# Filler matmuls kept in a running account, and head-masked queries written by ScalarE, in a fused GRU, attention and mixture kernel

**Trace summary.** How to read it: one execution, slowest core, us unless ns; L and a number is a source line. 1 busy time by engine, 2 the same in 40 slices (tenths; PEclk the granted TensorE clock), 3 DMA queues, 4 the chain that set the end, 5 groups by cost and what they waited for, 6 DMA issues and landing times.

```text
span 740.0 us, 15011 instructions
## 1 busy us (share of the span) xinstructions
PE 699.2 (94%) x5159; PEld 602.1 (81%) x5159; DVE 340.9 (46%) x2036; ACT 301.6 (41%) x1417; POOL 110.5 (15%) x80
## 2 busy tenths in 40 slices
PE   8999999999999998999999999999999999797986
PEld 6778888798878987898878989798878988475765
DVE  2444644464544543354454545454454444442423
ACT  1323332454434442444434543454434524343642
POOL 2000030303030300203030111102030120304100
PEclk9999999799987997589986999699987978897997
DMA  7000000000000000000000000000000000000000
GB/s 276 2 1 1 1 3 1 1 1 1 5 1 1 1 2 8 1 1 2 1 4 2 1 2 6 0 1 2 1 5 1 1 1 5 0 1 2 5 1 4
DMA packets 2097, 6.62 MB, mean 9 GB/s; under 512 B 352, under 2 KB 1376, under 8 KB 1760
## 3 DMA queue, kind: packets, MB, share of 16 engines
q1 hardware_dynamic: 2016, 5.61, 2.0%
HBM read 5.09 MB, written 0.52 MB: 8 GB/s over the span
## 4 chain that ended last, share of the span: by engine, by line
PE 87%; DVE 5%; ACT 4%; issue 3%; POOL 1%; DVEq 0%; POOLq 0%
PE b L268 32%; PE bk_r L268 26%; PE bk_h L268 17%; PE bk_z L268 9%; PE b L272 4%; DVE run L688 1%; ACT L632 1%; DVE h L713 1%; POOL r_h L1051 1%; DVE ao_m L898 1%; ACT p_e L600 1%; DVE new L710 1%; ACT p_t L610 1%; ACT th L548 0%; ACT gf L632 0%
## 5 line engine op out<-in xcount | busy, mean ns | idle before, releaser
L268 PE MATMUL bk_h<-idle 128*128 128x384 bf16 (+8 forms) x543 | 122.2, 328 | 3.1 <-POOLq L1066 1.4
L268 PE MATMUL bk_r<-idle 128*128 128x384 bf16 (+6 forms) x562 | 117.7, 317 | 1.1 <-DVE idle L995 1.1
L710 DVE SCALAR_TENSOR_TENSOR new<-tz,th 128x4 f32<-128x4 f32 x256 | 44.0, 172 | 143.5 <-ACT th L548 143.0
L541 ACT ACTIVATE tr<-bk_r 128x4 f32<-128x4 f32 x256 | 44.4, 174 | 153.5 <-PE bk_r L268 151.6
L268 PE MATMUL bk_r<-kept,u_half 128*128 128x4 f32 x510 | 98.1, 263 | 7.4 <-DVE kept L705 4.8
L268 PEld LDWEIGHTS bk_r<-new,u_half 128*128 128x128 f32 x510 | 84.0, 204 | 22.1 <-DVE new L710 3.4
L268 PE MATMUL bk_z<-h,u_half 128*128 128x4 f32 x512 | 98.3, 262 | 3.1 <-DVE h L713 3.1
L698 DVE SCALAR_TENSOR_TENSOR g_in<-tr,h 128x4 f32<-128x4 f32 x256 | 46.0, 180 | 116.7 <-ACT tr L541 115.1
L268 PEld LDWEIGHTS bk_h<-g_in,u_half 128*128 128x128 f32 x512 | 83.4, 203 | 18.4 <-issue 3.4
L548 ACT ACTIVATE th<-bk_h 128x4 f32<-128x4 f32 x256 | 44.3, 173 | 126.7 <-PE bk_h L268 124.8
L268 PEld LDWEIGHTS bk_r<-kept,u_half 128*128 128x128 f32 x510 | 82.7, 204 | 10.1 <-DVE kept L705 6.2
(11 more groups left out here) (196 smaller groups left out, 1098.5 us busy)
## 6 DMA issues: line engine op xcount, KB each, us to landing
ffn_sb<-ffn SPq DMA_DIRECT2D x1, 1986.0 KB, 13.5
mix_sb<-mix SPq DMA_DIRECT2D x1, 1416.0 KB, 9.2
rec_sb<-rec SPq DMA_DIRECT2D x1, 576.0 KB, 3.3
x_sb<-xT SPq DMA_DIRECT2D x1, 512.0 KB, 6.3
out<-fin SPq DMA_DIRECT2D x8, 64.0 KB, 1.6
cst_sb<-cst SPq DMA_DIRECT2D x1, 462.0 KB, 5.4
vec_sb<-vec SPq DMA_DIRECT2D x1, 16.5 KB, 3.2
```

Of the source, the lines that this page charges most:

```text
L268: return pe.matmul(o, w, r, start=start, stop=stop, skip_group_check=True)
L541: act.activation(tr[:, t % 2, :], at(bk_r, t), ACT.Tanh, scale=0.5).then_inc(R["r_act"], 1)
L710: dve.scalar_tensor_tensor(new[:, nxt, :], tz[:, t % 2, :], 1.0, th[:, t % 2, :], ALU.add, ALU.mult).then_inc(R["new_ready"], 1)
```

**Timings so far.**

| what | value |
|---|---|
| timed executions | 741.92, 790.89, 792.54 us |
| median | 790.89 us |
| span of the profiled execution | 740.0 us |
| TensorE matmul busy | 699.2 us (94%) |
| TensorE weight load busy | 602.1 us (81%) |
| VectorE busy | 340.9 us (46%) |
| ScalarE busy | 301.6 us (41%) |
| GpSimd busy | 110.5 us (15%) |
| chain that ended last | TensorE 87%, VectorE 5%, ScalarE 4%, issue 3%, GpSimd 1% |
| mean granted TensorE clock | 0.905 |

**Task.**

```python
def step(h, xs):                       # GRU, 256 steps in sequence
    xzt, xrt, xht = xs
    z = jax.nn.sigmoid(xzt + h @ U_z + vz)
    r = jax.nn.sigmoid(xrt + h @ U_r + vr)
    hh = jnp.tanh(xht + r * h @ U + vh)
    h_new = (1.0 - z) * h + z * hh
    return (h_new, h_new)
...
q = _rms(heads(wq), qn_w)              # 16 heads of 8
k = _rms(heads(wk), kn_w)
scores = jnp.einsum('bhqd,bhkd->bhqk', q, k) * HD ** (-0.5)
scores = jnp.where(causal[None, None], scores, -jnp.inf)
attn = jax.nn.softmax(scores, axis=-1)
ao = jnp.einsum('bhqk,bhkd->bhqd', attn, v)
```

**Modification.**

`keep_clock` no longer sets its count to zero at the end of a half step. It takes the wanted number off and carries what was streamed beyond it, up to 1,700 columns, into the next half steps. The wanted number is 850 in every chunk, where it was 1,000 in the first two and 1,150 in the others. The masked queries, four GpSimd multiplications on a copy that ScalarE made, become 16 ScalarE writes, one for each head, straight from the PSUM bank that holds the transposed queries. They are issued two at a time over eight half steps, from step 21.7 on, after the last score matmul of the tile before; GpSimd's four operations, ScalarE's copy and TensorE's wait for them go.

```diff
-        WINDOW, WINDOW_BOTH = 1000, 1150
+        WINDOW, CARRY = 850, 1700
...
                 while streamed[0] < window[0]:
                     n = min(3 * P, window[0] - streamed[0])
                     mm(bk[:, P:P + n], idle[:, 0:P], idle[:, 0:n], start=False)
-                streamed[0] = 0
+                streamed[0] = min(streamed[0] - window[0], CARRY)
...
             def gru(advance, c, R, before):
-                streamed[0] = 0
                 for t in range(TC):
...
                     if m == 0:
                         pe.wait_ge(S["kc_ready"], 1)
-                    if m % 2 == 0:
-                        pe.wait_ge(S["qm_ready"], m // 2 + 1)
...
             def one_pass(c, R, before, nk):
                 if nk:
-                    window[0] = WINDOW_BOTH
                     gru(pacer(part1(c - 1), attention(c - 2, nk), mixture()), c, R, before)
...
-            def part1(i):
+            def part1(i, after_scores=True):
...
-                yield 21.3
-                act.wait_ge(S["qt_ps"], 1)
-                act.copy(q_f[:, :, :], b0[:, P:2 * P].rearrange("p (b t) -> p b t", b=B)).then_inc(S["qf_ready"], 1)
+                for h in range(HEADS):
+                    yield 21.7 + h // 4 + 0.6 * (h % 4 // 2)
+                    if h == 0:
+                        act.wait_ge(S["qt_ps"], 1)
+                        if after_scores:
+                            act.wait_ge(S["sc_ps"], 2 * G)
+                    act.activation(q_m[:, :, h, :], b0[:, P:2 * P].rearrange("p (b t) -> p b t", b=B), ACT.Copy,
+                                   scale=part("cst", "head_f", h, 1)).then_inc(S["qm_ready"], 1)
...
-            def heads_of_q():
-
-                for h in range(0, HEADS, HG):
-                    pool.tensor_tensor(q_m[:, :, h:h + HG, :], bcast(q_f[:, :, :], 2, [P, B, HG, TC]),
-                                       part("cst", "head_f", h, HG).unsqueeze(1).unsqueeze(3)
-                                       .to_broadcast([P, B, HG, TC]), ALU.mult).then_inc(S["qm_ready"], 1)
```

More of the change, by code:

```diff
@@ L121, in build @@
         q_n, q_s, k_n = sb("q_n", P), sb("q_s", P), sb("k_n", P)
-        v_n, k_f, q_f = sb("v_n", P), sb("k_f", P), sb("q_f", B, TC)
+        v_n, k_f = sb("v_n", P), sb("k_f", P)
         q_m = sb("q_m", B, HEADS, TC)
@@ L162, in build @@
             sh_ready up_ps ge_ready shd_ps dn_ps acc_ready x2_ready ms_ready r1_ready hn_ready hn_ps hnf_ready qkv_ps
-            sq_ready ssh_ready rh_ready qn_ready qs_ready kn_ready qt_ps kt_ps qm_ready qf_ready kf_ready vn_ready kc_ready vc_ready
+            sq_ready ssh_ready rh_ready qn_ready qs_ready kn_ready qt_ps kt_ps qm_ready kf_ready vn_ready kc_ready vc_ready
             sc_ps nmax_ready pe_ready pt_ps pt_ready pv_ps inv_ready aom_ready ao_ps aof_ready wo_ps x3_ready
@@ L666, in one_pass @@
                 else:
-                    gru(pacer(part1(0)) if before else pacer(), c, R, before)
+                    gru(pacer(part1(0, after_scores=False)) if before else pacer(), c, R, before)
             chunks(act, "act", one_pass)
@@ L1087, in _ @@
                     sigmoid_e()
-                    heads_of_q()
                     part1()
```

**Estimate beforehand.** The prediction took the GRU recurrence, with TensorE's work beyond its waiting time, as the bound. From the profiled 740 us, 740 - 8 - 15 + 8 = 725 us; with part of the timed surplus kept, 735 us, range 700 to 790 us.

**Effect.** Change in run time: +29.6%.

The changed kernel took 966.46 us (median of four executions, 957.52 to 987.46). The kernel before, timed beside it, took 741.92 to 792.54 us. The ratio is 1.296, with a 95% interval of 1.289 to 1.304: 30% slower. It compares the faster executions of each kernel, which for the kernel before lie at 742 us and not at 791 us.

What follows compares the result with a forecast made beforehand.

Steps and rivals of the forecast that it cites:

- 113 us at the half clock: Over all slices from 129.5 to 610.5 us, some 113 us at 1.2 GHz, 62 half steps of about 1.82 us.
- What bounds the kernel: The GRU recurrence, TensorE to ScalarE to VectorE and back, lengthened by TensorE work beyond that loop's waiting time.
- The small filler matmuls behind real work: At full clock, 76 half steps with about 1,056 columns of real work lose a 94-column matmul: 76 x 0.11 = 8 us.
- The saving at the half clock: At 1.2 GHz, the account removes half of the filler in 62 half steps: 62 x 0.25 = 15 us saved.
- ScalarE's writes, 8 us: 16 added ScalarE writes per tile fit badly ahead of the second tanh: 1 us for each of 8 tiles, 8 us added.
- GpSimd's part off the path: GpSimd's work on the masked queries was off the path, so taking it away yields nothing.
- The way to the other side: 850 columns lose the clock within chunks or after handover; half of 384 attention half steps take 1.3 us; 865 us; slower 0.18.

**Why the prediction was wrong.**

The measured cause is TensorE's clock. The profiled execution spent 768 of 955.6 us at 1.2 GHz after the change and 141 of 740.0 us before, and both halves of the new account do it. With ScalarE's writes alone, and the account as before, the kernel took 702.31 to 754.35 us. Lowering the number to 850 on top of that, without carry, made it 870.75 to 883.36 us; the carry on top of it, with the old numbers and a reset at each chunk, 825.77 to 868.24 us; both, 953.85 to 965.45 us; and without the reset, the change itself, 957.52 to 987.46 us.

The step that failed: the prediction took 113 us at the half clock as given and only asked what less filler saves there (15 us). The filler was what ended these stretches. In the kernel before, nine filler matmuls in a row, issued for a table load on ScalarE (2.93 us at 315 us), stand in each of the six attention chunks of the loop where the clock went from 0.50 to 1.00: it rose within the nine or up to 1.1 us behind them. The carry books the dense matmuls ahead of that point against them, and four were left (1.26 us); the clock rose with the four in three of the six chunks after the change, and in two of them with the count also reset at each chunk. With these columns then exempted from the carry, eight stood there, the clock rose with them in all six, and the time fell from 953.85 and 965.45 us to 867.81 and 903.04 us. The carry also empties half steps: with the old numbers, two in a row of no filler and 24 columns stood right ahead of a fall that lasted 31 us, and with the filler of the old account in these two half steps the clock stayed at 1.00.

The Trainium skill, page "TensorE: Matmul & The Clock Gate", section "Part 1: The HAM clock gate (the "warmup" mystery)", says the throttled clock is the default and activity is what releases it. The trace agrees: the clock returned at the end of 2.93 us of dense filler before the change, and stayed at 0.50 behind the 1.26 us that were left of it at 230 us after the change.

Point by point:

- What bounds the kernel, the recurrence with TensorE's own work on its path, held in part: the chain is 95% TensorE after the change, 87% before, and ScalarE and VectorE, the other two stations of the loop, have 3% together.
- The small filler matmuls behind real work, 76 of 94 columns for 8 us, did go. Their gain can't be seen beside 216 us of loss, and no run measured it alone.
- The saving at the half clock, 15 us: wrong in sign. A half step of filler alone took 1.52 us at 1.2 GHz, and 0.845 us at 2.4 GHz before. The lower number made such a stretch only a little cheaper: the first chunk took 97.6 us at 1.2 GHz after the change, and 99.4 us with 1,000 columns and ScalarE's writes alone. The time at 1.2 GHz became far longer.
- ScalarE's writes, 8 us: a write took 0.37 us and not the 0.30 us of the copy it was read from, but with the writes alone the kernel was no slower than before, so that their cost does not show.
- GpSimd's part off the path: nothing contradicts it, as that same run was no slower.
- The way to the other side named the right mechanism, the clock lost within the chunks and not regained, at 865 us and a chance of 0.18. It was too small: it lengthened half of the half steps of the attention chunks to 1.3 us, while the first two chunks, without attention, ran at 1.2 GHz as well and a half step of filler alone there took 1.52 us.

What stays open: why the clock fell at the very start of the profiled execution after the change, at 13 to 14 us, and not in the one before. The run with ScalarE's writes alone fell there too with the old account, so that the account is not needed for it. The first chunk took 97.6 us after the change and 55.8 us before, so that 42 of the 216 us lost need not be the account's doing. What the change does is to leave the clock down after that: in that run it came back at the handover to the second chunk, at 112 us, and after the change at 358 us. Open is also whether the missing dense rows are all of the carry's harm at 850 columns.

**What to carry to other kernels.**

In this kernel, work that was issued to hold the clock was not paid for by work that came earlier. An account that carries credit over time takes away the dense stretches that bring the clock back; count it per stretch and let no credit pay for a planned burst. Before cutting filler, look in the trace at what stands just ahead of each rise of the granted clock, and put a price on losing the rise, not on the filler.

**What the runs showed of the hardware.**

A TensorE that counts as busy all the time can sit at the low clock: 24.00 of 24.00 us busy at 0.50 in the first chunk after the change.

Filler that held the full clock did not bring it back here. Without carry, 850 columns for a half step held 1.00 for the 54 us of the first chunk; with the old account and ScalarE's writes alone, 1,000 columns did not regain it between 14 and 110 us, once it was lost (granted clock 0.51 from 12 to 110 us). Nor was the holding sure: the kernel with 850, the carry and a reset at each chunk lost it at about 47 us, within the first chunk (0.96 from 40 to 48 us, 0.50 from 48 to 84 us).
